# Attention on one core: scores through a ring of three 1024-column PSUM buffers, exponentials of 1024 columns, probability matmuls in halves

**Profiler page.** The page is one execution under the profiler, slowest core; times in us unless marked ns, Lnnn a source line. Parts: engine busy times, 40 slices in busy tenths (PEclk is TensorE's granted clock), DMA queues, the critical chain, the costliest instruction groups (busy, mean ns, idle before and its releaser), DMA issues.

```text
span 2857.2 us, 52625 instructions
## 1 busy us (share of the span) xinstructions
PE 2597.7 (91%) x16512; PEld 1362.0 (48%) x16512; DVE 2243.2 (79%) x3753; ACT 1880.4 (66%) x3495; POOL 569.8 (20%) x796
## 2 busy tenths in 40 slices
PE   7789999999999999999999999978379999999993
PEld 3323223223223223223322222227279999999993
DVE  8898778778878878778778787707568998888885
ACT  0027777767777767777777677763168888888882
POOL 0332202202202202202203100015722222222222
PEclk9879999999999999999999999996589999999997
DMA  1000000000000000000001000003545464554434
GB/s 65 15 1 1 1 1 1 1 2 1 1 1 1 1 2 1 1 1 1 1 19 42 1 1 1 1 5 107 178 140 144 114 171 117 139 149 115 115 55 136
DMA packets 85336, 132.25 MB, mean 46 GB/s; under 512 B 15648, under 2 KB 74400, under 8 KB 79008
## 3 DMA queue, kind: packets, MB, share of 16 engines
q1 hardware_dynamic: 63264, 101.21, 11.2%
q0 software_dynamic: 21888, 28.72, 5.4%
HBM read 164.52 MB, written 40.87 MB: 72 GB/s over the span
## 4 chain that ended last, share of the span: by engine, by line
PE 80%; DVE 8%; issue 4%; ACT 3%; POOL 3%; DMA 1%; ACTq 0%; SPq 0%; POOLq 0%; DVEq 0%
PE bank L584 19%; PE bank L596 18%; PE wide L554 14%; PE bank L716 12%; PE wide L735 6%; PE bank L735 6%; POOL slots L477 3%; PE bank L541 2%; ACT probs L787 2%; DVE mpart L931 1%; PE bank L562 1%; PE wide L701 1%; DVE qk L909 1%; DVE kq L906 1%; DVE kq L903 1%
## 5 line engine op out<-in xcount | busy, mean ns | idle before, releaser
L787 ACT ACTIVATE probs<-bank 128x512 f32<-128x512 f32 x2048 | 1166.2, 596 | 452.2 <-PE bank L584 420.4
L931 DVE TENSOR_REDUCE mpart<-wide 128x1 f32<-128x1024 f32 x1024 | 1222.7, 1219 | 302.3 <-PE wide L554 299.1
L584 PE MATMUL bank<-kq 98*128 98x512 bf16 x2048 | 780.7, 386 | 45.6 <-ACT probs L787 16.6
L554 PE MATMUL wide<-kq 96*128 96x512 bf16 x2048 | 625.8, 388 | 18.8 <-DVE mpart L931 10.0
L584 PEld LDWEIGHTS bank<-kq 98*128 98x128 bf16 x2048 | 195.1, 96 | 887.2 <-ACT probs L787 740.1
L596 PE MATMUL bank<-probs,vw 128*20 128x512 f32 x4096 | 541.1, 600 | 8.1 <-ACT probs L787 5.8
L716 PE MATMUL bank<-w_r,h_r 128*128 128x256 f32 x2880 | 384.3, 283 | 1.2 <-DVE kq L1141 1.2
L716 PEld LDWEIGHTS bank<-w_r,h_r 128*128 128x128 f32 x2880 | 362.6, 192 | 1.4 <-DVE kq L1141 1.4
L488 POOL DMA_INDIRECT acc<-kq,dest x120 | 194.0, 1617 | 547.3 <-DVE kq L1141 506.7
L554 PEld LDWEIGHTS wide<-kq 96*128 96x128 bf16 x2048 | 193.0, 99 | 130.3 <-DVE mpart L931 24.2
L735 PE MATMUL wide<-x_r,w_r 128*128 128x256 f32 x1440 | 209.2, 289 | 6.4 <-DVE w_r L1093 4.9
(11 more groups left out here) (148 smaller groups left out, 2257.4 us busy)
## 6 DMA issues: line engine op xcount, KB each, us to landing
v_all<-w_exp SPq DMA_DIRECT2D x120, 1024.0 KB
kq<-slots SPq DMA_DIRECT2D x60, 264.0 KB, 3.1
bdn_sb<-b_exp SPq DMA_DIRECT2D x60, 128.0 KB, 2.1
kq<-x_t SPq DMA_DIRECT2D x8, 512.0 KB, 3.6
v_all<-x SPq DMA_DIRECT2D x4, 1024.0 KB, 9.8
acc<-kq SPq DMA_DIRECT2D x4, 1024.0 KB, 4.7
v_all<-acc SPq DMA_DIRECT2D x4, 1024.0 KB, 9.9
out<-v_all SPq DMA_DIRECT2D x4, 1024.0 KB, 4.5
```

Of the source, the lines that this page charges most:

```text
L554: last = nc.tensor.matmul(wide[i % 2][:, c * 512:(c + 1) * 512], kq[0:SPLIT, slot, 0, h, t * P:(t + 1) * P], kq[0:SPLIT, slot, 1, h, half ...
L584: nc.tensor.matmul(banks[4 + h % 2][:, :], kq[0:ROWS, slot, 1, h, kt * P:(kt + 1) * P], kq[0:ROWS, slot, 0, h, qc * QC:(qc + 1) * QC], sta ...
L787: nc.scalar.activation(probs[:, step % 2, h, :], banks[4 + h % 2][:, :], ACT.Exp, scale=float(1.0 / np.sqrt(HD))).then_inc(s_exp, 1)
L931: nc.vector.tensor_reduce(mpart[:, h, i // NK, i % NK:i % NK + 1], wide[i % 2][:, :], X, ALU.max).then_inc(s_Sred, 1)
```

**Old kernel.**

| what | value |
|---|---|
| median time | 2863.57 us |
| profiled execution, its span | one execution, 2857.2 us |
| PE busy | 2597.7 us, 91% |
| DVE busy | 2243.2 us, 79% |
| ACT busy | 1880.4 us, 66% |
| POOL busy | 569.8 us, 20% |
| chain that ended last | PE 80%, DVE 8%, issue 4%, ACT 3% |
| attention, share by slices | slices 3 to 26 of 40 (71.4 us each) |
| ACT's exponentials, 400 to 1400 us | 1174, so 3.41 us for 4 of them (one step) |

**Reference program.**

```python
q, k = rotary(x @ wq.T + bq), rotary(x @ wk.T + bk); v = x @ wv.T + bv    # x: 2 x 2048 x 256, 16 heads of 16
attn = softmax(q @ k.T / sqrt(16)); out = (attn @ v) @ wo.T + bo
x = layernorm(x + out)
topw, sel = top_k(x @ Wg, 3)                    # 12 experts, hidden 1024
y = sum over the 3 chosen e of softmax(topw)[e] * (gelu(x @ Wup[e] + bup[e]) @ Wdown[e] + bdown[e])
x = layernorm(x + y)
```

**Patch.** PSUM is laid out as three buffers of 1024 columns, used in turn by the max scores and by the scores of two heads at once, and two banks of 512. One exponential covers two heads (1024 columns). A step is two halves, each with: scores of a pair of heads, half (256 queries) of the previous step's product with the values, one max score of 1024 columns. The stores of the turned operands move from VectorE to ScalarE. The max scores run 38 items ahead (before: 38 as well). All 8 groups are unrolled, and the last product and output of a group are no longer drained at its end but follow in the next group's steps.

```diff
+HALF_Q = QC // 2
+PPG = HPG // 2
...
-    wide = [nc.alloc_psum_tensor(f"wide{i}", [P, SW], f32) for i in range(2)]
-    banks = [wide[i // 2][:, (i % 2) * 512:(i % 2 + 1) * 512] for i in range(4)]
-    banks += [nc.alloc_psum_tensor(f"bank{i}", [P, 512], f32) for i in range(4, 8)]
+    wide = [nc.alloc_psum_tensor(f"wide{i}", [P, SW], f32) for i in range(3)]
+    banks = [wide[i // 2][:, (i % 2) * 512:(i % 2 + 1) * 512] for i in range(6)]
+    banks += [nc.alloc_psum_tensor(f"bank{i}", [P, 512], f32) for i in range(6, 8)]
...
+    LEAD = HPG * KC + 6
+    T_STEPS = 40
     PARTS = 2 * HPG * 5
...
+    def ring_of_max(n):
+        return (n if n < LEAD else 2 * n - LEAD + 1) % 3
+
+    def ring_of_scores(m):
+        return (LEAD + m + min(m, NG * N_S - LEAD)) % 3
...
+    def rows_due(n):
+        n -= 3
+        return [n // KC] if 0 <= n < NG * N_S and n % KC == KC - 1 else []
+
+    def turns_due(g, step, pair):
+        k = 2 * step + pair
+        return [N_T * (g + 1) + u for u in range(N_T) if u * 2 * T_STEPS // N_T == k and g + 1 < NG]
...
         # TensorE
+            def max_scores(n):
+
+                g, qc, h, t, half = place(n)
+                if qc == 0 and t == 0 and half == 0:
+
+                    pe.wait_ge(s_Tev, N_T * g + 4 * (h + 1))
+                buffer = ring_of_max(n)
+                ring[buffer].clear()
+                t = qc * NQ + t
+                for c in range(2):
+                    last = nc.tensor.matmul(wide[buffer][:, c * 512:(c + 1) * 512], kq[0:SPLIT, g % 2, 0, h, t * P:(t + 1) * P],
+                                            kq[0:SPLIT, g % 2, 1, h, half * SW + c * 512:half * SW + (c + 1) * 512],
+                                            start=True, stop=True)
+                last.then_inc(s_S, 1)
+                ring[buffer].last = (s_Sred, n + 1)
...
-                nc.tensor.matmul(banks[4 + h % 2][:, :], kq[0:ROWS, slot, 1, h, kt * P:(kt + 1) * P],
-                                 kq[0:ROWS, slot, 0, h, qc * QC:(qc + 1) * QC], start=True, stop=True).then_inc(s_ST, 1)
+                buffer = ring_of_scores(m)
+                ring[buffer].clear()
+                for hh in range(2):
+                    h = 2 * pair + hh
+                    last = nc.tensor.matmul(wide[buffer][:, hh * 512:(hh + 1) * 512], kq[0:ROWS, g % 2, 1, h, kt * P:(kt + 1) * P],
+                                            kq[0:ROWS, g % 2, 0, h, qc * QC:(qc + 1) * QC], start=True, stop=True)
+                last.then_inc(s_ST, 1)
+                ring[buffer].last = (s_exp, m + 1)
...
+            def pv(n, half):
...
+                if half == 0:
...
+                    pe.wait_ge(s_exp, PPG * (n + 1))
+                part_q = slice(half * HALF_Q, (half + 1) * HALF_Q)
                 for h in range(HPG):
-                    last = nc.tensor.matmul(banks[6][32 * h:32 * h + VW, :], vw[:, slot, kt, h, :], probs[:, step % 2, h, :],
-                                            start=(kt == 0), stop=(kt == TPB - 1), tile_position=(0, 32 * h))
-                last.then_inc(s_pv, 1)
+                    last = nc.tensor.matmul(banks[6][32 * h:32 * h + VW, part_q], vw[:, g % 2, kt, h, :], probs[:, n % 2, h, part_q],
+                                            start=(kt == 0 and half == 0), stop=(kt == TPB - 1), tile_position=(0, 32 * h),
+                                            skip_group_check=True)
+                if half == 1:
+                    last.then_inc(s_pv, 1)
...
+            for g in range(NG):
                 for step in range(N_STEP):
+                    n = N_STEP * g + step
+                    for pair in range(PPG):
+                        scores(g, step, pair)
+                        if n:
+                            pv(n - 1, pair)
+                        i = max_due(PPG * n + pair)
+                        if i is not None:
+                            max_scores(i)
+                        for m in rows_due(LEAD + PPG * n + pair):
+                            max_rows(m)
+                        for k in turns_due(g, step, pair):
+                            turn_parts(k)
+                    if n % TPB == 3 and n > TPB:
+                        outputs(n // TPB - 1)
...
         # ScalarE
+            def keep_parts(k):
+                g, u = divmod(k, N_T)
+                h, o, half = u // 4, u // 2 % 2, u % 2
+                act.wait_ge(s_T, k + 1)
+                nc.scalar.activation(kq[0:SPLIT, g % 2, o, h, half * SW:(half + 1) * SW], banks[7][0:SPLIT, :].bitcast(bf16),
+                                     ACT.Copy).then_inc(s_Tev, 1)
...
+                    for pair in range(PPG):
+                        m = PPG * n + pair
+                        act.wait_ge(s_ST, m + 1)
+                        if n >= 2:
+
+                            act.wait_ge(s_pv, n - 1)
+                        nc.scalar.activation(probs[:, n % 2, 2 * pair:2 * pair + 2, :].rearrange("p h q -> p (h q)"),
+                                             wide[ring_of_scores(m)][:, :], ACT.Exp, scale=float(1.0 / np.sqrt(HD))).then_inc(s_exp, 1)
+                        for r in rows_due(LEAD + m):
+                            keep_rows(r)
+                        for k in turns_due(g, step, pair):
+                            keep_parts(k)
```

VectorE's part changes in the buffer it reads and in having no stores of operands:

```diff
+            def reduce_scores(n):
+
+                g, qc, h, t, half = place(n)
+                m = n // KC
+                dve.wait_ge(s_S, n + 1)
+                nc.vector.tensor_reduce(mpart[:, h, t, half:half + 1], wide[ring_of_max(n)][:, :], X, ALU.max).then_inc(s_Sred, 1)
```

More of the change, by code:

```diff
@@ L235, in program, with place, max_due @@
     KC = NQ * NK
[L236 to L244, removed]
-    PARTS = 2 * HPG * 5
[L247 to L259, removed]
+    LEAD = HPG * KC + 6
+    T_STEPS = 40
+    PARTS = 2 * HPG * 5
+    def ring_of_max(n):
+        return (n if n < LEAD else 2 * n - LEAD + 1) % 3
+    def ring_of_scores(m):
+        return (LEAD + m + min(m, NG * N_S - LEAD)) % 3
+    def place(n):
+        g, n = divmod(n, N_S)
+        qc, n = divmod(n, HPG * KC)
+        h, n = divmod(n, KC)
+        return g, qc, h, n // NK, n % NK
+    def max_due(m):
+        n = LEAD + m
+        return n if n < NG * N_S else None
+    def rows_due(n):
[4 more added lines that the diff above has]
+        return [N_T * (g + 1) + u for u in range(N_T) if u * 2 * T_STEPS // N_T == k and g + 1 < NG]
     POOL_SHARE = 8
@@ L526, in _ @@
             pe.wait_ge(s_ones, 4)
[L530 to L567, removed]
+            class Latest:
                 last = None
@@ L573, in clear, with turn_parts @@
                         pe.wait_ge(*self.last)
-            def scores(g, slot, step, h):
+            misc, ring = Latest(), [Latest() for _ in range(3)]
+            def turn_parts(k):
+                g, u = divmod(k, N_T)
+                h, o, half = u // 4, u // 2 % 2, u % 2
+                misc.clear()
+                if u % 4 == 0:
+                    pe.wait_ge(s_aug, 6 * (HPG * g + h + 1))
+                pst = banks[7][0:SPLIT, :].bitcast(bf16)
+                for t in range(8):
+                    last = nc.tensor.transpose(pst[:, t * P:(t + 1) * P], aug[:, h % 2, o, half * 8 + t, :], identb[:, :])
+                last.then_inc(s_T, 1)
+                misc.last = (s_Tev, k + 1)
@@ L576, in scores, with max_rows @@
+            def max_rows(m):
+                misc.clear()
+                pe.wait_ge(s_nm, m + 1)
+                for t in range(NQ):
+                    last = nc.tensor.matmul(banks[7][SPLIT:ROWS, t * P:(t + 1) * P], nm[:, m % 2, t, :],
+                                            identb[:, :], start=True, stop=True)
+                last.then_inc(s_M, 1)
+                misc.last = (s_Mev, m + 1)
+            def scores(g, step, pair):
                 qc, kt = step // TPB, step % TPB
-                n = HPG * (N_STEP * g + step) + h
+                m = PPG * (N_STEP * g + step) + pair
@@ L578, in scores @@
                 if kt == 0:
-                    pe.wait_ge(s_Mev, N_M * g + HPG * qc + h + 1)
-                if step or h >= 2:
-                    pe.wait_ge(s_exp, n - 1)
-                nc.tensor.matmul(banks[4 + h % 2][:, :], kq[0:ROWS, slot, 1, h, kt * P:(kt + 1) * P],
-                                 kq[0:ROWS, slot, 0, h, qc * QC:(qc + 1) * QC], start=True, stop=True).then_inc(s_ST, 1)
-            def pv(g, slot, step, misc):
-                qc, kt = step // TPB, step % TPB
[L589 to L594, removed]
-                for h in range(HPG):
-                    last = nc.tensor.matmul(banks[6][32 * h:32 * h + VW, :], vw[:, slot, kt, h, :], probs[:, step % 2, h, :],
-                                            start=(kt == 0), stop=(kt == TPB - 1), tile_position=(0, 32 * h))
-                last.then_inc(s_pv, 1)
@@ L600, in outputs @@
-            def outputs(g, qc, misc):
+                    pe.wait_ge(s_Mev, N_M * g + HPG * qc + 2 * pair + 2)
```

(161 more changed lines are left out.)

**Effect.** Change in run time: -0.3%.

| | before | after |
|---|---|---|
| median time | 2861.11 us (2858.23 to 2864.18, 7 runs) | 2852.74 us (2852.54 to 2854.15, 7 runs) |
| ratio after / before | | 0.997 (95% interval 0.9959 to 0.998) |
| profiled execution, its span | 2857.2 us | 2852.1 us |
| PE, DVE, ACT busy | 91%, 79%, 66% | 92%, 77%, 66% |
| first exponential starts at | 194.4 us | 185.1 us |

A gain of 0.3%, about a seventh of what was forecast. The lower half of the table is read from the starts of the exponentials in the two traces (a step is the time from one step's first exponential to the next one's). Between the first and the last exponential the changed kernel takes longer than the kernel before (1725.0 us against 1720.5): it gains ahead of the first and at the group boundaries, and loses it in the steps themselves. Attention ends at about 1915 us, some 55 us later than the 1860 that the slices were read as.

What follows compares the result with a forecast made beforehand. TensorE's in-order stream, stretched by short score buffers, was taken to set attention's pace. 512 steps x 0.1 = 51 us plus about 15 us for loop turns and group drains gave 66 us less: 2798 us, range 2735 to 2875.

Steps and rivals of the forecast that it cites:

- 51 of the 66 us: Attention steps: 512 x 0.1 = 51 us gained; the other about 15 us from loop turns and group drains that go.
- +0.12 us: Value product on TensorE: cut in halves it pays its fill twice, adding 0.12 us a step.
- a half-step near 1.45 us: a step of 2.90 to 2.95, 0.1 us less: Plain attention step: with ring and halves it falls from 3.04 us to 2.90 to 2.95.
- the waits that the ring would remove: Plain step: about 0.33 us of TensorE waits for an exponential to free its buffer, most of it removed.
- Its buffer must come round within a little over one half-step: Max score's buffer: VectorE's reduction still takes 1.22 us, so a half-step was put near 1.45 us.
- shrink little: Turned operands, maximum rows, outputs and loop turns: their 0.37 us a step shrinks little, as ScalarE's stores delay exponentials.
- About 15 us for three loop turns: Loop turns and group ends: about 15 us gained from three loop turns and the group drains that go.
- The ways to be slower: Attention steps: costlier halves and late exponentials give 3.5 us a step, kernel about 2910 us; chance of slower 0.19.
- the halves at 0.7 us each instead of 0.55: Value product on TensorE, the slower case: halves cost more than a second fill, 0.7 us each instead of 0.55.
- The stalls at every store: Operand stores on ScalarE, the slower case: late exponentials stall the product at every store; a step takes 3.5 us.

**Why the prediction was wrong.**

**Forecast: 2798 us, 63 us less. Measured: 2852.7 against 2861.1, 8.4 us less.** (The forecast was made from 2863.6, the time known then, less 66.) The time lies within the stated range, but the gain is a seventh of the one forecast. That the direction held was in part luck: the steps in which 51 of the 66 us were to be gained lost 40, and the gain comes from the group boundaries and from an earlier first exponential that was not foreseen.

**Main cause.** In the attention steps TensorE's in-order stream is the limit, and each block of the float32 value product among bf16 score matmuls costs about 0.21 us beside its streaming: 0.09 ahead of it and 0.12 behind. Cutting the product in halves made two blocks a step out of one, which is by estimate 0.21 us x 512 steps = 108 us, and that is what the more even order that the halves bring took away in waits (about 0.20 us in a plain step). Plain steps went from 3.04 to 3.06 us. Shown by runs: with the halves alone put into the kernel before, without the ring, the plain step was 3.06 us and the kernel 2855.4 us; with the pieces doubled but no more switches, 3.07 us and 2858.1; with the pieces doubled and switches between them too, 3.62 us and 3126.5, 268 us for some 1024 more blocks.

**The step that failed: "+0.12 us" for the product paid twice, and with it "a half-step near 1.45 us: a step of 2.90 to 2.95, 0.1 us less".** I took the product as 0.98 us long, of which 0.12 is not streaming. That counts only the gap behind it. The other 0.09 us stands ahead of it, in the interval of the score matmul before, which is 0.31 us there and 0.22 elsewhere; I booked it among the waits that the ring would remove. So the stream before was 7 x 0.22 + 0.31 + 0.99 = 2.84 us rather than 2.70, its waits 0.20 rather than 0.33, and the stream after 3.06. The term of the sum, 512 x 0.1 = 51 us gained, came out as up to 10 us lost (512 x 0.02).

What makes the cost is the change between matmuls in narrow column strips and matmuls over 96 to 128 columns, not the change between float32 and bf16. Four bf16 matmuls with 2 weight columns that write two partitions (a set of maximum rows) cost the same 0.09 us ahead and 0.1 us behind; four float32 transposes over 128 columns cost neither; and where the maximum rows follow directly behind the product, 0.09 us less passes than where scores do.

The Trainium skill, page "TensorEngine Tiling (Array Packing)", section "Key Properties", says that changing the tiling mode, as against the tile, drains TensorE. The product uses four column strips and the scores the whole array; by that rule every change of block costs and every further piece within a block does not, and the traces agree: 0.56 and 0.57 us for eight and for sixteen passes in one block, 0.34 us for each quarter that stands alone. No run changed the strips without the number of weight columns (20 or 2 against 96 and more), so which of these two makes the cost is open.

**"Its buffer must come round within a little over one half-step"** (the buffer of a max score, freed by VectorE's reduction): right that it binds. From a max score's start to the scores that reuse its buffer pass 1.98 us, which is two half-steps of 1.53 less the scores (0.52) and the half product (0.56) that lie ahead of the max score: no slack. It cost nothing in plain steps, but each set of maximum rows cost 0.58 us over four steps instead of 0.42 before, 20 us over the 128 sets. With the max score ahead of the half product the same set cost 0.22 us and the kernel took 2821.7 us, 31 less. A whole product instead of halves, in that order, took 76 us more (2897.6): there the max score waited for an exponential to free its buffer.

**The extras (turned operands, maximum rows, outputs) "shrink little"**: too hopeful, they grew. The steps inside groups grew by 40 us in all (1662.1 to 1702.1), and by 50 without the last 18 steps of attention, which have no max scores and fell from 52.2 to 42.3 us. By the figures above about 20 of the 50 are the maximum rows and at most 0.02 x 512 = 10 the plain part of every step; the operand stores on ScalarE are 11, as the kernel with them back on VectorE was 10.9 us quicker in these steps. The other 9 or so are not assigned.

**"About 15 us for three loop turns" and the group drains**: the mechanism right, the size too small. The seven boundary steps fell from 56.1 to 21.7 us, 34.4 us: a drain alone cost 3.3 us each, 23 in all, and the three loop turns 11.5 more, up to 5 each, mostly TensorE idle on issue. I had counted the loop turns, from a 4.7 us wait that is one of the two in the 9.2 us of waits on issue, and almost nothing for the drains.

**Not in the prediction**: the first exponential starts 9.3 us earlier, and with the operand stores back on VectorE 6.9 of them were gone. Two things go together here: VectorE is relieved of the first stores, and TensorE's granted clock between 110 and 200 us is 0.79 of full speed instead of 0.70 (38 us at 1.2 GHz between 120 and 196 us instead of 55), and 0.68 with the stores back. How much of the 9.3 us is either one, no run separates.

Together: 9.3 and 34.4 gained, 40 lost, and about 1 us in what lies around them: the 5.1 us between the two profiled spans (the medians are 8.4 us apart).

**The ways to be slower**: the halves at 0.7 us each instead of 0.55 was the right place to look. A block costs 0.56 + 0.09 = 0.65 us. The stalls at every store that were to come with it did not bring 3.5 us a step (3.37 us on average). It was priced as a risk of one in five and belonged in the sum.

**What to carry to other kernels.**

On an engine that runs in order, price a block of different matmuls by the starts on both sides of it: the interval of the matmul ahead of the block can hold part of its cost, and it looks like a wait. Before cutting such a block to smooth a pipeline, multiply that cost by the number of new blocks; cutting it into pieces that stay together cost 5 us here for twice the pieces. In a ring of buffers that two consumers share, let the claim with the longer round be made ahead of an unrelated block, not behind it: the block is then part of its slack.

**What the runs showed of the hardware.**

- A block of float32 matmuls in four column strips of 20 columns among bf16 matmuls over the whole array costs about 0.21 us beside its streaming, for 512 as for 256 queries; for single quarters in between 0.24 us, and 0.28 with the wait that they meet.
- The type is not what costs: four bf16 matmuls with 2 weight columns cost 0.09 us ahead and 0.1 us behind as well, four float32 transposes over 128 columns cost neither, and from the product straight to the 2-column matmuls nothing is added (0.22 us from start to start, 0.31 to the scores).
- Sixteen passes of 128 columns in strips take 0.57 us, eight of 256 columns 0.56 us: more and shorter passes, even with as many more weight loads of 20 columns, cost 0.01 us there.
- An exponential of 1024 columns from PSUM takes 1.02 us, of 512 columns 0.60: 0.17 us saved for a pair. In the plain step nothing of it showed (3.06 us with either); in the last steps, which have no max scores, a step took 2.28 us with the ring and the wide exponentials and 2.45 us without.
- A turn of the hardware loop, with the pipeline drained, left TensorE idle for 4.5 us from 624 us on, and in that wait its granted clock fell to 1.2 GHz for 6.8 us.
